# Graph attention with layer norm: the edge masks move from VectorE to GpSimd, one step ahead and as bytes

## The chip, the cores and the metric

The kernel runs on one core of a Trainium2 chip. The metric is the device time of one execution in microseconds (us). The engines are called PE (TensorE), DVE (VectorE), ACT (ScalarE), POOL (GpSimd) and SP (SyncE, which here only issues DMAs).

## The reference, cut to what matters

Eight graphs of 2048 nodes with 256 features each. `adj` is a 0/1 matrix of int32 for each graph, 16 MB each.

```
Wh = einsum('bnd,od->bno', x, W)
s1, s2 = Wh @ a[:256], Wh @ a[256:]
e = leaky_relu(s1[:, :, None] + s2[:, None, :], 0.2)
e = where(adj > 0, e, -9e15)
out = layernorm(x + softmax(e, -1) @ Wh)
```

## The kernel before

**Tiles and steps.** The rows of all graphs are cut into 128 tiles of 128 rows; four tiles are a group, 32 groups in all (4 for each graph). A step `s` is one tile: in it PE multiplies the 16 column tiles of weights of tile `s` with `v` (`L485`, `L487`, `L489`: 48 matmuls into `acc`), and prepares tile `s + 16` of the next graph (`ps_x`: transposed rows of x; `ps_w`: the product with W; ACT and DVE make `xT`, `dj`, `qc` and `v` from these). Steps -16 to -1 only prepare. The steps of a program are written out for the first two graphs and the last, and run in a loop over pairs of graphs between them.

**The masks.** A quad is a group's 512 rows by 512 columns of `adj`. SP loads it into one of four slots of `adj_q` (128 partitions, 2048 int32 each, 1 MB; `load_quad`, `L284`) once the quad four places before it has been made into a mask (`mask_ok`). `mask_quad` on DVE (`L701`, `L702`) turns the slot into one byte for each word: the fp8 code of -1.0 where there is an edge, 0 elsewhere, four bytes to a 32-bit word of `mask`. In step `s` DVE makes the mask of quad `s + 5`, and PE transposes that of quad `s + 4` into `ps_t` (`L436`, four transposes). `weights` (`L719`, four instructions) multiplies the bytes with max(`s1r`, `cq`), where the 32-bit words hold two f16 halves, and writes the weights `w` of a later step.

**Words and order.** `cq` (`L709`) copies four values of `words`. POOL makes `words` once in a group (`L384`, `L387`), behind ACT's `qc` of the group's last tile, and in each step the layer norm's small chain `ve`, `rs`, `nm`, `nb` (`L395` to `L402`), which waits for DVE's `mv` (`L685`) and for which ACT's `yb` (`L556`) waits. Every engine runs its instructions in the order in which they are written, held by semaphores; there is no scheduler.

**The start.** The first four quads (`first_masks`) are made in DVE's steps -11, -8, -4 and -2, and weighted (`first_quad`) in steps -10, -6, -3 and -1. The second row of s1 values goes out through DRAM (`s_rows`, `L580`, an ACT-issued DMA) and is read back by SP (`s1r`, `L302`); behind that read stand on SP's queue the next rows of x (`xg`, `L309`) and the quads 4 to 7 of `adj` (`L284`).

Of the kernel before, what the change touches and what calls it, by code (L numbers as in the profile page):

```python
# [37 lines left out]
ALU = mybir.AluOpType  # L38
# [3 lines left out]
F8 = mybir.dt.float8e4  # L42
I32 = mybir.dt.int32
U32 = mybir.dt.uint32
U8 = mybir.dt.uint8
# [22 lines left out]
def gat_kernel(nc, x, adj, W, a, out):  # L68
# [3 lines left out]
    R = 4  # L72
    GR = R * P
    GN = N // GR
    TQ = 4
    QC = TQ * P
# [12 lines left out]
    with ExitStack() as ctx:  # L89
# [6 lines left out]
        def sem(name):  # L96
            return ctx.enter_context(nc.semaphore(name))
# [54 lines left out]
        stored = [sem(f"stored{i}") for i in range(2)]  # L152
        mask_ok = sem("mask_ok")
        maskT_ps = sem("maskT_ps")
        w_ok = sem("w_ok")
# [67 lines left out]
        class At:  # L223


            def __init__(self, b, gp, gpar, c, par):
                self.b, self.gp, self.gpar, self.c, self.par = b, gp, gpar, c, par
                self.G = b * GN + gp * 2 + gpar
                self.s = self.G * 4 + c
                last = isinstance(b, int) and isinstance(gp, int)  # L230
                G = self.G if last else 0
                self.main = not (last and self.G < 0)
                self.after_first = not last or self.s > 0

                self.proj = not last or G + 4 < GROUPS
                self.xpose = not last or self.s + 17 < STEPS
                self.s1_out = not last or -3 <= G < GROUPS - 3

                self.split = not last or 0 <= G < GROUPS - 1
                self.row = last and self.s == -11  # L240
                self.first_masks = {-11: 1, -8: 2, -4: 3, -2: 4}.get(self.s) if last else None
                self.first_quad = {-10: 0, -6: 1, -3: 2, -1: 3}.get(self.s) if last else None
                self.mask = not last or TQ <= self.s + 5 < STEPS

# [124 lines left out]
        def _(pool):  # L369
# [5 lines left out]
            K = 3  # L375

            def group(b, gp, gpar, par):
                for c in range(4):
                    at = At(b, gp, gpar, c, par)
                    if c == 2 and at.proj:  # L380

# [4 lines left out]
                        wait(pool, hi_chain, at.G + 5)  # L386
                        nc.gpsimd.tensor_tensor(word_half[:, bass.ds(at.G * 4 + 16, 4), :, LOW],  # L387
                                                word_half[:, bass.ds(at.G * 4 + 16, 4), :, HIGH], four,
                                                ALU.subtract).then_inc(words_ok, 1)
# [228 lines left out]
        def _(dve):  # L618
# [78 lines left out]

            def mask_quad(slot, group_of, c):

                wait(dve, adj_in[slot], (group_of + 1) * 16)  # L700
                nc.vector.memset(spare[:, 4 + c:5 + c], 0.0)  # L701
                nc.vector.tensor_scalar(  # L702
                    mask[:].bitcast(F8)[:, slot * QC * R:(slot + 1) * QC * R].rearrange("p (j r) -> p r j", r=R),
                    adj_q[:, slot], 0, -1.0, ALU.is_gt, ALU.mult, saturate=False).then_inc(mask_ok, 1)

            def neighbours(c, first):
# [5 lines left out]
            def weights(c, m, slot, quad):  # L712
# [3 lines left out]
                nc.vector.memset(spare[:, 8 + c:9 + c], 0.0)  # L716
                edges = ps_t[c % 2][:].bitcast(F8)
                for j in range(TQ):
# [9 lines left out]
            def group(b, gp, gpar, par):  # L728
# [4 lines left out]
                for c in range(4):  # L733
# [3 lines left out]
                    rows = Finish(at)  # L737
                    if at.first_masks:
                        mask_quad(at.first_masks - 1, 0, c)
                    if at.mask:  # L740

                        slot, group_of = ((c + 1) % TQ, at.G + (c + 5) // TQ)
                        mask_quad(slot, group_of, c)
                    if rows.on:
# [146 lines left out]
```

## Time and profile before

| | us |
|---|---|
| median of 3 runs | 907.66 |
| lowest and highest | 906.27, 909.56 |
| profiled execution, its own time | 904.09 |
| its span, first to last instruction | 902.2 |
| mean granted PE clock of its full speed | 0.984 |

The span is what the trace covers; the profiled execution's own time holds 1.89 us around it and lies 3.57 us under the median. A busy PE in this profile is one with a matmul in flight.

### The profile page before, as it was taken

How to read it: one execution, taken by the hardware profiler on the slowest of the kernel's cores; microseconds unless marked ns; L12 is line 12 of the kernel's file. 1: busy time of each engine (PE TensorE's matmuls, PEld its weight loads, DVE VectorE, ACT ScalarE, POOL GpSimd, SP SyncE). 2: the span in 40 equal slices, each digit the busy share in tenths (PEclk: the TensorE clock that was granted, in tenths of full speed). 3: DMA queues.
4: the chain of work that ended last, by engine and by line, in shares of the span. 5: the costliest groups of instructions: out<-in, count | busy, mean ns of one | idle time of the engine just before them, and what ended most of it. 6: DMA issues, size and time to landing. Idle time of an engine off the chain costs nothing.

```text
span 902.2 us, 22694 instructions
## 1 busy us (share of the span) xinstructions
PE 866.8 (96%) x7700; PEld 766.1 (85%) x7700; DVE 770.8 (85%) x2005; ACT 238.7 (26%) x651; POOL 157.8 (17%) x582
## 2 busy tenths in 40 slices
PE   6579999999999999899999999989999999999996
PEld 4368888888888888788888888878888888888885
DVE  3778888989889899789899888889888998989962
ACT  5312222222232222232222322222322223211111
POOL 0011211112112121112121121111121211211111
PEclk9779999999999999999999999999999999999998
DMA  8399889897889988778987888977778997779600
GB/s 292 57 314 230 214 222 260 217 267 214 203 193 247 263 237 245 166 196 242 244 254 214 209 217 215 255 228 236 199 217 197 243 268 246 218 174 242 219 25 25
DMA packets 141030, 194.48 MB, mean 216 GB/s; under 512 B 21536, under 2 KB 71456, under 8 KB 140960
## 3 DMA queue, kind: packets, MB, share of 16 engines
q1 hardware_dynamic: 107168, 176.70, 72.7%
q10 hardware_dynamic: 33792, 16.85, 6.4%
q8 instruction: 44, 0.72, 0.3%
q14 instruction: 26, 0.21, 0.1%
HBM read 176.69 MB, written 16.84 MB: 215 GB/s over the span
## 4 chain that ended last, share of the span: by engine, by line
PE 93%; DVE 3%; issue 2%; ACT 1%; DMA 0%; DVEq 0%; POOL 0%; POOLq 0%; SPq 0%
PE acc L487 25%; PE acc L489 25%; PE acc L485 25%; PE ps_w L466 9%; PE ps_t L436 6%; PE ps_x L427 3%; DVE w L719 1%; DVE v L767 0%; DVE mask L702 0%; DVE xT L642 0%; DMA a_sb<-in_L_gnn_a 0%; ACT v L595 0%; PE acc L417 0%; ACT dj L589 0%; DVE st L679 0%
## 5 line engine op out<-in xcount | busy, mean ns | idle before, releaser
L487 PE MATMUL acc<-v,w 128*128 128x257 f16 x2048 | 562.9, 275 | 0.0
L485 PE MATMUL acc<-v,w 128*128 128x257 f16 x2048 | 558.4, 273 | 0.0
L489 PE MATMUL acc<-v,w 128*128 128x257 f16 x2048 | 556.4, 272 | 0.0
L719 DVE SCALAR_TENSOR_TENSOR w<-s1r,cq,ps_t 128x512 f32<-128x512 f32 x512 | 348.4, 742 | 0.2 <-DVE cq L709 0.2
L485 PEld LDWEIGHTS acc<-v,w 128*128 128x128 f16 x2048 | 198.4, 97 | 30.5
L489 PEld LDWEIGHTS acc<-v,w 128*128 128x128 f16 x2048 | 201.9, 99 | 26.1
L487 PEld LDWEIGHTS acc<-v,w 128*128 128x128 f16 x2048 | 199.1, 97 | 25.9
L702 DVE TENSOR_SCALAR mask<-adj_q 128x2048 fp8e4<-128x2048 int32 x128 | 176.7, 1380 | 4.7 <-issue 4.7
L556 ACT ACTIVATE yb<-yb,nb,rs 128x256 f32<-128x256 f32 x128 | 76.9, 601 | 290.0 <-POOL nb L402 290.0
L572 ACT ACTIVATE xT<-ps_x 128x256 f16<-128x256 f32 x128 | 49.0, 383 | 315.7 <-PE ps_x L427 315.6
L395 POOL TENSOR_TENSOR ve<-mv,consts 128x1 f32<-128x1 f32 x128 | 24.3, 190 | 523.5 <-DVE mv L685 523.1
L642 DVE SCALAR_TENSOR_TENSOR xT<-ps_x,xT 128x256 f16<-128x256 f32 x129 | 54.5, 423 | 69.6 <-ACT xT L572 61.7
L466 PE MATMUL ps_w<-wt_hl,xT 128*128 128x259 f16 x768 | 112.3, 284 | 0.0
L466 PEld LDWEIGHTS ps_w<-wt_hl,xT 128*128 128x128 f16 x768 | 77.5, 101 | 10.8
L436 PE MATMUL ps_t<-ident,mask 128*128 128x128 f32 x512 | 78.3, 276 | 5.9 <-DVE mask L702 5.9
L398 POOL TENSOR_TENSOR rs<-ve,consts 128x1 f32<-128x1 f32 x128 | 70.2, 549 | 12.0
L767 DVE SCALAR_TENSOR_TENSOR v<-ps_w,dj,v 128x257 f32 (+1 forms) x128 | 61.6, 482 | 8.9 <-ACT v L595 8.9
L436 PEld LDWEIGHTS ps_t<-ident,mask 128*128 128x128 f32 x512 | 60.9, 142 | 8.9 <-issue 5.7
L673 DVE SCALAR_TENSOR_TENSOR yb<-acc,rd,xr 128x256 f32<-128x256 f32 x128 | 60.9, 476 | 1.0
L595 ACT ACTIVATE v<-ps_w,dj 128x257 f32 (+1 forms) x128 | 61.2, 478 | 0.6 <-issue 0.3
L427 PE MATMUL ps_x<-ident,xg 128*128 128x128 f32 x242 | 47.9, 280 | 11.6 <-DMA xg<-in_x 7.4
L679 DVE BATCH_NORM_STATS2 st<-yb 128x6 f32<-128x256 f32 x128 | 54.7, 427 | 0.2
(57 smaller groups left out, 277.1 us busy)
## 6 DMA issues: line engine op xcount, KB each, us to landing
adj_q<-in_adj SPq DMA_DIRECT2D x128, 1024.0 KB, 10.3
xr<-in_x SPq DMA_DIRECT2D x34, 512.0 KB, 12.7
out_y<-yb ACTq DMA_DIRECT2D x32, 512.0 KB, 9.4
xg<-in_x SPq DMA_DIRECT2D x31, 512.0 KB, 5.1
s1r<-s_rows SPq DMA_DIRECT2D x31, 256.0 KB, 4.2
s_rows<-words ACTq DMA_DIRECT2D x32, 2.0 KB
w_sb<-in_L_gnn_W SPq DMA_DIRECT2D x1, 256.0 KB, 2.6
a_sb<-in_L_gnn_a SPq DMA_DIRECT2D x1, 2.0 KB, 2.5
```

Source lines behind the costliest of these rows:

```text
L398: nc.gpsimd.tensor_tensor(rs[:, i:i + 1], ve[:, i:i + 1], consts[:, 1:2], ALU.pow).then_inc(pool_chain, 1)
L427: mm = pe.transpose(ps_x[:, kb * P:(kb + 1) * P], rows[:, u // 4, u % 4, kb * P:(kb + 1) * P], ident[:])
L436: mm = pe.transpose(ps_t[c % 2][:, i * P:(i + 1) * P], mask[:, t * P:(t + 1) * P], ident[:])
L466: mm = pe.matmul(ps_w[c % 2][:, 0:NM], xT[:, c % 2, xp, kb, :], wt_hl[:, wp, kb, :], start=(kb == 0 and xp + wp == 0), stop=(kb == KB - 1 ...
L485: mm = pe.matmul(out, w_half[:, gpar, t, HIGH, c * P:(c + 1) * P], v[:, par, t, HI, 0:DV], start=(t == 0), stop=False)
L487: mm = pe.matmul(out, w_half[:, gpar, t, HIGH, c * P:(c + 1) * P], v[:, par, t, LO, 0:DV], start=False, stop=False)
L489: mm = pe.matmul(out, w_half[:, gpar, t, LOW, c * P:(c + 1) * P], v[:, par, t, HI, 0:DV], start=False, stop=(t == NT - 1))
L556: nc.scalar.activation(yb[:, slot, c], yb[:, slot, c], ACT.Identity, bias=nb[:, c % 2:c % 2 + 1], scale=rs[:, c % 2:c % 2 + 1]).then_inc(o ...
L595: nc.scalar.activation(vt[:, HI, 0:DV], bank[:, NX:NX + DV], ACT.Identity, scale=dj[:, i:i + 1]).then_inc(hi_ok, 1)
L702: nc.vector.tensor_scalar(mask[:].bitcast(F8)[:, slot * QC * R:(slot + 1) * QC * R].rearrange("p (j r) -> p r j", r=R), adj_q[:, slot], 0, ...
L719: last = nc.vector.scalar_tensor_tensor(out=w[:, slot, c * TQ + j], in0=s1r[:, slot], scalar=cq[:, c % 2, j:j + 1], in1=edges[:, j * GR:(j ...
L767: nc.vector.scalar_tensor_tensor(out=vt[:, LO, 0:DV], in0=ps_w[i][:, NX:NX + DV], scalar=dj[:, i:i + 1], in1=vt[:, HI, 0:DV], op0=ALU.mult ...
```

## The change

POOL makes the masks, in the step before: in step `s` the mask of quad `s + 6`, at the head of its step, ahead of `words` and of the norm's chain. It writes bytes 1 and 0 (`U8`) in place of the fp8 codes of -1.0 and 0. `weights` on DVE reads them as `U8`. As the sign of the weights changes, the low half of `words` is computed the other way round. The first four masks are made in POOL's steps -12, -11, -8 and -4. A semaphore `turn`, on which nobody waits, stands between the two waits and the mask. The waiting of SP on `mask_ok` and of PE on `mask_ok` is as it was.

```diff
-                self.first_masks = {-11: 1, -8: 2, -4: 3, -2: 4}.get(self.s) if last else None
+                self.first_masks = {-12: 1, -11: 2, -8: 3, -4: 4}.get(self.s) if last else None
-                self.mask = not last or TQ <= self.s + 5 < STEPS
+                self.mask = not last or TQ <= self.s + 6 < STEPS
...
+            def mask_quad(slot, group_of, turned):
+
+                wait(pool, adj_in[slot], (group_of + 1) * 16)
+                wait(pool, maskT_ps, turned)
+                pool.sem_inc(turn, 1)
+                nc.gpsimd.tensor_scalar(
+                    mask[:].bitcast(U8)[:, slot * QC * R:(slot + 1) * QC * R].rearrange("p (j r) -> p r j", r=R),
+                    adj_q[:, slot], 0, 1.0, ALU.is_gt, ALU.mult).then_inc(mask_ok, 1)
...
+                    if at.first_masks:
+                        mask_quad(at.first_masks - 1, 0, 0)
+                    if at.mask:
+
+                        mask_quad((c + 2) % TQ, at.G + (c + 6) // TQ, at.s + 3)
...
-            def mask_quad(slot, group_of, c):
-
-                wait(dve, adj_in[slot], (group_of + 1) * 16)
-                nc.vector.memset(spare[:, 4 + c:5 + c], 0.0)
-                nc.vector.tensor_scalar(
-                    mask[:].bitcast(F8)[:, slot * QC * R:(slot + 1) * QC * R].rearrange("p (j r) -> p r j", r=R),
-                    adj_q[:, slot], 0, -1.0, ALU.is_gt, ALU.mult, saturate=False).then_inc(mask_ok, 1)
-
-                edges = ps_t[c % 2][:].bitcast(F8)
+                edges = ps_t[c % 2][:].bitcast(U8)
```

On POOL at the start, before: the words of two groups stand next to each other.

```order
L384 TENSOR_TENSOR words<-qc,down 128x8 [waits ext_ok,consts_ok]
L387 TENSOR_TENSOR words<-words,qc 128x8 [waits hi_chain]
L384 TENSOR_TENSOR words<-qc,down 128x8 [waits ext_ok]
L387 TENSOR_TENSOR words<-words,qc 128x8 [waits hi_chain]
L384 TENSOR_TENSOR words<-qc,down 128x8 [waits ext_ok]
```

The same place after the change, from the first words to the fourth; `mask` is the instruction that was DVE's.

```order
L399 TENSOR_TENSOR words<-qc,down 128x8 [waits ext_ok,consts_ok]
L402 TENSOR_TENSOR words<-qc,words 128x8 [waits hi_chain]
L383 TENSOR_SCALAR mask<-adj_q 128x4x512 [waits adj_in0]
L383 TENSOR_SCALAR mask<-adj_q 128x4x512 [waits adj_in1]
L399 TENSOR_TENSOR words<-qc,down 128x8 [waits ext_ok]
L402 TENSOR_TENSOR words<-qc,words 128x8 [waits hi_chain]
L383 TENSOR_SCALAR mask<-adj_q 128x4x512 [waits adj_in2]
L399 TENSOR_TENSOR words<-qc,down 128x8 [waits ext_ok]
L402 TENSOR_TENSOR words<-qc,words 128x8 [waits hi_chain]
L383 TENSOR_SCALAR mask<-adj_q 128x4x512 [waits adj_in3]
L383 TENSOR_SCALAR mask<-adj_q 128x4x512 [waits adj_in0,maskT_ps]
L399 TENSOR_TENSOR words<-qc,down 128x8 [waits ext_ok]
```

Two masks now stand between the first and the second words, and the fourth words stand behind the mask of quad 4 (`adj_in0` for the second time). On DVE before, around the first mask, from step -12's last instructions to the first weights:

```order
L767 SCALAR_TENSOR_TENSOR v<-ps_w,dj,v 128x257 [waits hi_ok]
L701 MEMSET spare 128x1 [waits adj_in0]
L702 TENSOR_SCALAR mask<-adj_q 128x4x512
L642 SCALAR_TENSOR_TENSOR xT<-ps_x,xT 128x256 [waits xT_hi_ok]
L767 SCALAR_TENSOR_TENSOR v<-ps_w,dj,v 128x257 [waits hi_ok]
L642 SCALAR_TENSOR_TENSOR xT<-ps_x,xT 128x256 [waits xT_hi_ok]
L767 SCALAR_TENSOR_TENSOR v<-ps_w,dj,v 128x257 [waits hi_ok]
L709 TENSOR_SCALAR cq<-words 128x4 [waits words_ok]
```

The same place after:

```order
L768 SCALAR_TENSOR_TENSOR v<-ps_w,dj,v 128x257 [waits hi_ok]
L657 SCALAR_TENSOR_TENSOR xT<-ps_x,xT 128x256 [waits xT_hi_ok]
L768 SCALAR_TENSOR_TENSOR v<-ps_w,dj,v 128x257 [waits hi_ok]
L657 SCALAR_TENSOR_TENSOR xT<-ps_x,xT 128x256 [waits xT_hi_ok]
L768 SCALAR_TENSOR_TENSOR v<-ps_w,dj,v 128x257 [waits hi_ok]
L716 TENSOR_SCALAR cq<-words 128x4 [waits words_ok]
```

The memset and the mask are gone from DVE and the rest keeps its order. On POOL in the steady part after the change, one step with words and the head of the next; before, the same rows stand there without the two masks:

```order
L383 TENSOR_SCALAR mask<-adj_q 128x4x512 [waits adj_in0,maskT_ps]
L399 TENSOR_TENSOR words<-qc,down 128x8 [waits ext_ok]
L402 TENSOR_TENSOR words<-qc,words 128x8 [waits hi_chain]
L410 TENSOR_TENSOR ve<-mv,consts 128x1 [waits bn_ok]
L413 TENSOR_TENSOR rs<-ve,consts 128x1 [waits pool_chain,o_ok]
L415 TENSOR_TENSOR nm<-mv,rs 128x1 [waits pool_chain]
L417 TENSOR_TENSOR nb<-consts,nm 128x1 [waits pool_chain]
L383 TENSOR_SCALAR mask<-adj_q 128x4x512 [waits adj_in1,maskT_ps]
```

Each mask stands right behind the `nb` of the step before it, and ahead of the next `ve`, or of the next words where a group has them.

## Rows read from the trace of the kernel before

**Rows 1.** The profile's page: busy us of each engine, share of the span, instructions.

```profile
PE 866.8 (96%) x7700; PEld 766.1 (85%) x7700; DVE 770.8 (85%) x2005; ACT 238.7 (26%) x651; POOL 157.8 (17%) x582
```

**Rows 2.** Windows: length, then busy us of PE, PEld, DVE, ACT, POOL; clock; DMA.

```profile
100.00:400.00 300.00, 297.37 (x2687) 264.70 (x2686) 267.36 (x696) 82.44 (x224) 54.85 (x202) 1.00 0.85 225
400.00:850.00 450.00, 447.45 (x4044) 398.32 (x4042) 404.89 (x1044) 117.38 (x309) 82.54 (x304) 1.00 0.83 227
```

**Rows 3.** Waits of the whole run (us in total, times, longest): the steady part's stalls.

```profile
PEld ps_t L436 <- issue: 5.7, 2, 2.9
PE ps_t L436 <- DVE mask L702: 5.9, 3, 2.6
```

**Rows 4.** Timeline at the first of these stalls (start, us, engine, line).

```profile
366.05 1.38 DVE L702 TENSOR_SCALAR mask<-adj_q 128x2048 fp8e4<-128x2048 int32 x1
...
376.27 0.65 PE L436 MATMUL ps_t<-ident,mask 128*128 128x128 f32 x4 [2.63 <-DVE mask L702]
```

**Rows 5.** Groups by line (busy us, mean ns of one, then idle before).

```profile
L702 DVE TENSOR_SCALAR mask<-adj_q 128x2048 fp8e4<-128x2048 int32 x128 | 176.7, 1380 | 4.7 <-issue 4.7
...
L402 POOL TENSOR_TENSOR nb<-consts,nm 128x1 f32<-128x1 f32 x128 | 24.2, 189 | 10.0
...
L387 POOL TENSOR_TENSOR words<-words,qc (+1 forms) x32 | 6.6, 206 | 4.9 <-POOL words L384 4.3
...
L372 POOL TENSOR_SCALAR_AFFINE_SELECT ident<-ident 128x128 f32<-128x128 f32 x1 | 0.3, 292 | 0.2 <-POOL ident L370 0.2
```

**Rows 6.** Timeline of one steady step, POOL, ACT and DVE.

```profile
406.98 0.19 POOL L402 TENSOR_TENSOR nb<-consts,nm 128x1 f32<-128x1 f32 x1
...
409.13 1.38 DVE L702 TENSOR_SCALAR mask<-adj_q 128x2048 fp8e4<-128x2048 int32 x1
...
410.38 0.38 ACT L572 ACTIVATE xT<-ps_x 128x256 f16<-128x256 f32 x1 [2.58 <-PE ps_x L427]
...
411.53 0.16 DVE L709 TENSOR_SCALAR cq<-words 128x4 f32 x1
...
412.37 0.19 POOL L395 TENSOR_TENSOR ve<-mv,consts 128x1 f32<-128x1 f32 x1 [5.21 <-DVE mv L685]
```

**Rows 7.** Timeline where a group's words are made.

```profile
369.08 0.21 POOL L384 TENSOR_TENSOR words<-qc,down 128x8 f32 x1 [4.68 <-ACT qc L591]
```

**Rows 8.** Timeline of the start, steps -12 to -7.

```profile
16.43 0.21 POOL L387 TENSOR_TENSOR words<-words,qc 128x8 f16<-128x8 f16 x1
...
18.18 1.37 DVE L702 TENSOR_SCALAR mask<-adj_q 128x2048 fp8e4<-128x2048 int32 x1
...
19.69 0.49 ACT L595 ACTIVATE v<-ps_w,dj 128x257 f16<-128x257 f32 x1
...
21.05 0.26 ACT L589 ACTIVATE dj<-ps_w,consts 128x1 f32<-128x1 f32 x1 [0.29 <-PE ps_w L466]
...
22.27 0.16 DVE L709 TENSOR_SCALAR cq<-words 128x4 f32<-128x4 f32 x1
...
26.19 0.38 ACT L572 ACTIVATE xT<-ps_x 128x256 f16<-128x256 f32 x1 [2.98 <-PE ps_x L427]
...
27.24 0.41 DVE L642 SCALAR_TENSOR_TENSOR xT<-ps_x,xT 128x256 f16<-128x256 f32 x1
...
28.44 0.40 ACTq L580 DMA_DIRECT2D s_rows<-words  x1
```

**Rows 9.** SP's waits of the whole run: the read of the s1 rows.

```profile
SPq L302 <- DMA s_rows<-words: 29.6, 2, 28.2
```

**Rows 10.** Timeline of the start, steps -2 to 0.

```profile
48.88 0.66 PE L427 MATMUL ps_x<-ident,xg 128*128 128x128 f32 x2 [7.41 <-DMA xg<-in_x]
...
51.03 1.37 DVE L702 TENSOR_SCALAR mask<-adj_q 128x2048 fp8e4<-128x2048 int32 x1 [4.71 <-issue]
...
51.36 1.08 POOL L384 TENSOR_TENSOR words<-qc,down 128x8 f16<-128x8 f32 x1 [16.65 <-ACT qc L591]
...
52.45 1.12 PE L436 MATMUL ps_t<-ident,mask 128*128 128x128 f32 x4 [0.76 <-DVE mask L702]
```

More of the change, by code:

```diff
@@ L153, in gat_kernel @@
         mask_ok = sem("mask_ok")
+        turn = sem("turn")
         maskT_ps = sem("maskT_ps")
@@ L386, in group @@
                         wait(pool, hi_chain, at.G + 5)
-                        nc.gpsimd.tensor_tensor(word_half[:, bass.ds(at.G * 4 + 16, 4), :, LOW],
-                                                word_half[:, bass.ds(at.G * 4 + 16, 4), :, HIGH], four,
+                        nc.gpsimd.tensor_tensor(word_half[:, bass.ds(at.G * 4 + 16, 4), :, LOW], four,
+                                                word_half[:, bass.ds(at.G * 4 + 16, 4), :, HIGH],
                                                 ALU.subtract).then_inc(words_ok, 1)
@@ L737, in group @@
                     rows = Finish(at)
[L738 to L743, printed above, removed]
                     if rows.on:
```

## The prediction

> **What bounds the kernel now.** I read the page first: PE is busy for 866.8 of 902.2 us and DVE for 85% [rows 1]. Such a share is a mean over stages, so the windows come next: from 100 to 400 us PE is busy for 297.37 of 300, and from 400 to 850 us for 447.45 of 450, at the full clock [rows 2]. The steady part is PE's alone; what is taken off DVE there can bring at most the 2.63 and 2.55 us that are missing. The waits say that both are single stalls of the mask's transposes `ps_t`, put down to DVE's mask [rows 3] (the third of these waits, 0.76 us, lies at the start). But PE transposes quad `s + 4` while DVE makes `s + 5`: what was transposed at 376.27 us had been made at 366.05 [rows 4], nine microseconds before, and the weight loads of the same two stalls are put down to issue, 5.7 us [rows 3]. These are the two points where the loop over pairs of graphs starts again, and a loop still starts again after the change. I count them as staying.
>
> So PE's missing time is at the start, and there the timeline is to be followed step by step [rows 8 to 10].
>
> **The steady part: how long may POOL take?** The change removes 128 masks of 1380 ns from DVE, each with a memset [rows 5]. PE does not wait for DVE there, so this is worth nothing by itself. It adds 128 masks on POOL. The trace has no such operation there, so I call its length X. In a step POOL's chain ends with `nb` at 407.17 us (406.98 + 0.19) and the next `ve` comes at 412.37, after 5.21 us of waiting for DVE's `mv` [rows 6]. The mask stands just in this gap. Where words are made, POOL waits 4.68 us for ACT's `qc` first [rows 7]. So up to X = 4.7 nothing behind the mask is late. Between 4.7 and 5.2 only the words are, once in a group; DVE waits for these only where a new graph's weights begin, and PE works a step behind the weights. If a single mask is late, `ve` and `nb` are late and then ACT's `yb`; ACT has 2.58 us idle before its next `xT` [rows 6], which covers it. Above 5.2 every step is longer, and nothing covers that (a rival, below).
>
> The mask of quad `s + 6` ends at 407.17 + X and PE wants it at the start of its step `s + 2`, more than a step later. SP's next load of the slot waits for it. Before, DVE made the same quad's mask from 409.13 to 410.51 [rows 6]; so for X = 3.3 slots come free as before, and for less sooner. A quad must have landed 2 us earlier than before (407.17 against 409.13); DVE waited for one in no step but the first [rows 5, 10], and a late one meets the same slack as a late mask. I cost the loads at nothing.
>
> **X, from both sides.** The nearest in kind is POOL's select over one tensor, 128 elements in 292 ns [rows 5]. Against one element in 189 ns (`nb`) that is 0.81 ns for an element, so X = 0.19 + 2048 x 0.81 = 1.85 us at least; the mask has two operations, reads int32 and writes every fourth byte. The dearest row for an element is `words`, eight elements in 206 ns with two tensors read: (206 - 189) / 7 = 2.4 ns, so X = 5.1 us at most. I take 3.0, near the geometric middle and nearer to the select. Spans on POOL are rough, so these bounds are soft.
>
> The Trainium skill (GPSIMD Engine Reference, Performance versus the Vector engine) speaks against the move: it gives 4497 ns for an add of two fp32 tensors of 2048 elements on GpSimd against 2293 on VectorE, and calls VectorE the place for elementwise work. No row here shows such an add. With X = 4.5 by that figure, an estimate, the steady part would still fit and the sum below would come to +5.9 us; that is the first rival.
>
> **The start.** Three terms.
>
> First, DVE's masks at 18.18 and 25.98 us no longer hold up `xT`. Behind the first, ACT is busy with `v` until 20.18 (19.69 + 0.49) and then has an `xT` of 0.38, so its next `dj` can move from 21.05 to 20.6: 0.45 us gained, not 1.4. Behind the second, DVE's `xT` at 27.24 could start when ACT's is done, 26.19 + 0.38 = 26.6: 0.65 us [rows 8]. Together 1.1 us. They reach the end through one chain: `s_rows` goes out at 28.44 behind this `xT` [rows 8], SP waits 28.2 us of its time for it to land [rows 9], and only behind that wait does it issue `xg`, for which PE waits 7.41 us until 48.88, and quad 4 of `adj`, which DVE waits for until 51.03 [rows 10]. The later two masks of DVE at the start fall into that wait and bring nothing.
>
> Second, the lock. At 51.36 us POOL's `words` takes 1.08 us in place of 0.21 [rows 8, 10] and ends at 52.44, where the DVE mask that began at 51.03 ends (52.40): POOL stood still while DVE ran a tensor_scalar between two places in SBUF. After the change the parts are swapped. POOL's first mask can start at 16.64, behind the first words (its quad had landed by 18.18, when DVE began on it), and the second right behind it; they end at 16.64 + X and 16.64 + 2X. DVE's `cq` at 22.27, now 0.45 earlier at 21.8 [rows 8], is such a tensor_scalar, of four elements, and behind it stand the weights and all `xT` of DVE. With X = 3.0 the second mask ends at 22.64 and `cq` is 0.84 us late; below X = 2.6 nothing is; at X = 5.1 it is 5.0 us.
>
> The skill's page SBUF — State Buffer (Who interferes with whom) has a rule for this: VectorE in a two-port mode and GpSimd take a shared pair of ports for a whole instruction and the second one waits. The 1.08 us agree. No row shows the direction that the change makes; without it the sum would be 0.84 us smaller.
>
> The weights' own instructions (`L719`) read one tensor from SBUF and one from PSUM, and I expect neither a lock nor another price for bytes of another code in them.
>
> Third, at quad 4 the mask itself is on the path: it starts when the quad lands and PE's `ps_t` follows at once (51.03 + 1.38, then 52.45 [rows 10]). This grows by X - 1.38 = 1.62 us. The fourth words now stand behind this mask, and behind them the weights of quad 3; PE needs these only after 36 matmuls of its first tile, which covers the delay of some 2 us.
>
> **The sum.** 1.62 + 0.84 - 1.1 = +1.4 us for X = 3.0. The profiled execution would take 904.09 + 1.4 = 905.5 us. The median of the runs lies 3.57 us above it, so I set 907.66 + 1.4 = 909.1. By the bounds: X = 1.85 gives 0.47 - 1.1 = -0.6 us; X = 5.1 gives 3.72 + 5.0 - 1.1 = +7.6 us. If quad 4 lands earlier than 51.03 less the gain, PE can start as soon as its own work is done: 1.1 + 0.76 = 1.9 us gained at the most, 905.8. The tail behind the last tile has no mask and stays.
>
> A difference of 0.3%, 2.7 us, is about what a measurement of this kernel can tell from no change: three runs lie between 906.27 and 909.56.
>
> **The rivals.**
>
> *The start pays for a slow mask.* X between some 3.4 and 5.1, with the lock: the second mask delays `cq` by 16.64 + 2X - 21.8 and the mask on the path adds X - 1.38. The sum passes +2.7 us at X = 3.4 and reaches +7.6: 911 to 915 us. For it: two operations and a conversion, against a row with one; against it: the lock is shown for the other direction only, and without it even X = 5.1 costs 2.6.
>
> *POOL becomes the bound.* This is the one that makes it clearly slower. From X = 5.2 on the mask does not fit between `nb` and `ve`, and each step is longer by X - 5.2, some 120 times over: at X = 6.0, 0.8 x 120 = +96 us and with the start's share some 1010 us. For it: no row bounds X safely, and X = 5.1 by `words` is just under the gap. Against it: the select row says a third of that.
>
> *The stalls of the loop go.* If the two stalls of 2.6 us were DVE's mask after all, as the wait's name says, they go with it: -5.2, and with -0.6 at the start some 902 us. For it: the row's name, as the view puts a wait down to what came last. Against it: the mask wanted was made in the step before [rows 4], and PE's weight loads name issue.
>
> **Chances and range.** The forecast (within 2.7 us of before): 0.64. The slow start: 0.16. POOL the bound: 0.12. The stalls gone: 0.08. So faster 0.08, same 0.64, slower 0.28. The forecast's own range is 905 to 910.5 us (its bounds -1.9 and +2.7, with the runs' spread). For 8 in 10 I take in the slow start up to 915, and 904 below for the spread of runs; POOL the bound and most of the stalls are left out.
>
> **What would show it.** Right: POOL's mask of about 3 us, placed between `nb` and `ve` with `ve` still waiting for `mv`; PE at 447 us of 450 in the steady window; both stalls of `ps_t` at the loop's turn still there, now beside no mask of DVE; `cq` at the start ending with POOL's second mask; the first tile of PE 0 to 2 us later than before. The prediction fails if X is above 5.2 (then `ve` waits for nothing and PE waits for masks in every step), if POOL's masks make DVE's weights (`L719`) longer, or if `adj` lands too late for a mask that is made a step earlier.

## The result, and the profile after

The changed kernel takes 1270.76 us (median of 4 runs, 1268.84 to 1273.21) against 908.41 us (4 runs, 906.27 to 909.56) before: the ratio is 1.3995, with an interval of 1.3963 to 1.4027. It is 40% slower, far above the predicted range; the rival in which POOL becomes the bound is what happened.

The profiled execution took 1268.84 us with a span of 1266.9, against 904.09 and 902.2. Its page, busy time of each engine as in [rows 1]:

```profile
PE 965.1 (76%) x7700; PEld 804.0 (63%) x7700; DVE 1155.7 (91%) x1749; ACT 223.2 (18%) x651; POOL 1131.6 (89%) x710
```

PE has fallen from 96% to 76% and POOL has risen from 17% to 89%. DVE has lost 256 instructions (a mask and a memset, 128 times) and yet shows 385 us more: much of what counts as busy there is an instruction being held up. So the page alone would name DVE as the bound; the chain of work that ended last says otherwise:

```profile
POOL 56%; issue 19%; DVE 18%; PE 3%; POOLq 2%; DMA 2%; ACT 0%; SPq 0%; DVEq 0%
```

The window of the steady part (columns as in [rows 2], where PE worked for 447.45 us of 450):

```profile
400.00:850.00 450.00, 352.90 (x2820) 294.20 (x2820) 421.61 (x635) 81.46 (x235) 414.18 (x259) 0.92 0.59 159
```

The groups by line that answer to [rows 5]: the mask on POOL, and DVE's instructions that share the time with it.

```profile
L383 POOL TENSOR_SCALAR mask<-adj_q 128x2048 uint8<-128x2048 int32 x128 | 976.9, 7633 | 16.7 <-issue 8.1
L716 DVE TENSOR_SCALAR cq<-words 128x4 f32 (+1 forms) x128 | 623.6, 4872 | 46.3 <-POOL words L402 46.3
L726 DVE SCALAR_TENSOR_TENSOR w<-s1r,cq,ps_t 128x512 f32<-128x512 f32 x512 | 348.5, 744 | 1.2 <-issue 1.0
L694 DVE BATCH_NORM_STATS2 st<-yb 128x6 f32<-128x256 f32 x128 | 340.6, 2661 | 1.0 <-issue 0.8
```

One mask takes 7.63 us on POOL, against 1.38 on DVE and against the 3.0 us that I had taken for it. DVE's `cq`, four elements, has gone from 0.16 to 4.87 us, and `st`, which stands behind it and overlaps it, from 0.43 to 2.66. The weights (L726) are as long as before.

The waits (us in total, times, longest):

```profile
PE ps_t L451 <- POOL mask L383: 274.9, 125, 4.9
...
POOL ve L410 <- DVE mv L700: 61.2, 107, 3.9
...
ACT yb L571 <- POOL nb L417: 949.8, 128, 9.1
```

PE waits for a mask in 125 of 128 steps, where before it did so three times [rows 3]. The loads of `adj` are not what is late: POOL waited for a quad twice in the whole run, 5.4 us in all, both times at the start. One steady step, POOL and DVE with PE's transposes, shows how (start, length, engine, line, and idle time before):

```profile
593.70 7.63 POOL L383 TENSOR_SCALAR mask<-adj_q 128x2048 uint8<-128x2048 int32 x1
...
595.96 5.39 DVE L716 TENSOR_SCALAR cq<-words 128x4 f32 x1
...
601.39 0.66 PE L451 MATMUL ps_t<-ident,mask 128*128 128x128 f32 x4 [1.23 <-POOL mask L383]
601.42 0.18 DVE L700 BATCH_NORM_AGGREGATE mv<-st 128x2 f32<-128x6 f32 x1
601.68 0.19 POOL L410 TENSOR_TENSOR ve<-mv,consts 128x1 f32<-128x1 f32 x1 [0.35 <-DVE mv L700]
...
602.86 0.19 POOL L417 TENSOR_TENSOR nb<-consts,nm 128x1 f32<-128x1 f32 x1
603.67 7.63 POOL L383 TENSOR_SCALAR mask<-adj_q 128x2048 uint8<-128x2048 int32 x1 [0.62 <-issue]
```

The mask fills the gap between `nb` and `ve` [rows 6] and overflows it. DVE's `cq` begins at 595.96 and ends at 601.35, just when the mask does (601.33). Behind it `mv` is late, so POOL, done with the mask, still waits 0.35 us before `ve`.

**Where the 364.7 us of span went.** POOL's mask of quad 7 starts at 78.29 us, before it was 67.14 on DVE: 11.2 us for the start. From there the last mask, 120 steps on, starts at 1224.25, against 860.1: a step of 9.549 us in place of 6.608, which is 352.9 us. (These 11.2 us already hold the masks of quads 4 to 6 at POOL's pace.) The tail behind the last mask's start takes 42.7 us against 42.1. PE's granted clock is 0.92 in the window against 1.00 before, where it has 97 us idle against 2.55; it lies off the bound, and I give it no price of its own.

### The profile page after: what moved, and what is told of

Its sections match the earlier page's. It is cut to its first block, busy times and chain, and to the rows that moved or that the text cites. A ratio compares the mean times of both kernels' runs of the same rounds, so it can differ in the third digit from the quotient of the medians.

```text
span 1266.9 us, 22718 instructions
## 1 busy us (share of the span) xinstructions
PE 965.1 (76%) x7700; PEld 804.0 (63%) x7700; DVE 1155.7 (91%) x1749; ACT 223.2 (18%) x651; POOL 1131.6 (89%) x710
## 4 chain that ended last, share of the span: by engine, by line
POOL 56%; issue 19%; DVE 18%; PE 3%; POOLq 2%; DMA 2%; ACT 0%; SPq 0%; DVEq 0%
POOL mask L383 48%; DVE cq L716 11%; DVE w L726 4%; POOL rs L413 4%; POOL nm L415 1%; POOLq L248 1%; POOL ve L410 1%; DVE yb L688 1%; DMA s_rows<-words 1%; PE acc L502 1%; PE acc L504 1%; PE acc L500 1%; DMA adj_q<-in_adj 1%; POOL nb L417 1%; DVE v L768 1%
## 5 line engine op out<-in xcount | busy, mean ns | idle before, releaser
L383 POOL TENSOR_SCALAR mask<-adj_q 128x2048 uint8<-128x2048 int32 x128 | 976.9, 7633 | 16.7 <-issue 8.1
L716 DVE TENSOR_SCALAR cq<-words 128x4 f32 (+1 forms) x128 | 623.6, 4872 | 46.3 <-POOL words L402 46.3
L502 PE MATMUL acc<-v,w 128*128 128x257 f16 x2048 | 578.7, 283 | 0.0
L500 PE MATMUL acc<-v,w 128*128 128x257 f16 x2048 | 576.6, 282 | 0.0
L504 PE MATMUL acc<-v,w 128*128 128x257 f16 x2048 | 570.2, 278 | 0.0
L726 DVE SCALAR_TENSOR_TENSOR w<-s1r,cq,ps_t 128x512 f32<-128x512 f32 x512 | 348.5, 744 | 1.2 <-issue 1.0
L694 DVE BATCH_NORM_STATS2 st<-yb 128x6 f32<-128x256 f32 x128 | 340.6, 2661 | 1.0 <-issue 0.8
L451 PE MATMUL ps_t<-ident,mask 128*128 128x128 f32 x512 | 98.7, 324 | 274.9 <-POOL mask L383 274.9
L500 PEld LDWEIGHTS acc<-v,w 128*128 128x128 f16 x2048 | 205.9, 101 | 37.6
L504 PEld LDWEIGHTS acc<-v,w 128*128 128x128 f16 x2048 | 207.8, 101 | 32.5
L502 PEld LDWEIGHTS acc<-v,w 128*128 128x128 f16 x2048 | 205.8, 100 | 32.8
L481 PE MATMUL ps_w<-wt_hl,xT 128*128 128x259 f16 x768 | 133.7, 321 | 0.0
L481 PEld LDWEIGHTS ps_w<-wt_hl,xT 128*128 128x128 f16 x768 | 87.0, 113 | 18.5
L413 POOL TENSOR_TENSOR rs<-ve,consts 128x1 f32<-128x1 f32 x128 | 71.7, 560 | 12.1
L410 POOL TENSOR_TENSOR ve<-mv,consts 128x1 f32<-128x1 f32 x128 | 24.3, 190 | 61.2 <-DVE mv L700 61.2
L442 PE MATMUL ps_x<-ident,xg 128*128 128x128 f32 x242 | 54.4, 312 | 5.4 <-DVE xT L657 3.6
```

The lines of the kernel that those rows point to most:

```text
L383: nc.gpsimd.tensor_scalar(mask[:].bitcast(U8)[:, slot * QC * R:(slot + 1) * QC * R].rearrange("p (j r) -> p r j", r=R), adj_q[:, slot], 0, ...
L413: nc.gpsimd.tensor_tensor(rs[:, i:i + 1], ve[:, i:i + 1], consts[:, 1:2], ALU.pow).then_inc(pool_chain, 1)
L451: mm = pe.transpose(ps_t[c % 2][:, i * P:(i + 1) * P], mask[:, t * P:(t + 1) * P], ident[:])
L481: mm = pe.matmul(ps_w[c % 2][:, 0:NM], xT[:, c % 2, xp, kb, :], wt_hl[:, wp, kb, :], start=(kb == 0 and xp + wp == 0), stop=(kb == KB - 1 ...
L500: mm = pe.matmul(out, w_half[:, gpar, t, HIGH, c * P:(c + 1) * P], v[:, par, t, HI, 0:DV], start=(t == 0), stop=False)
L502: mm = pe.matmul(out, w_half[:, gpar, t, HIGH, c * P:(c + 1) * P], v[:, par, t, LO, 0:DV], start=False, stop=False)
```

## Experiments

The leading theory is that POOL's throughput sets the step: a mask of 7.63 us and the chain from `ve` to `nb` on one engine. The rival is that the lock does it: each mask holds DVE's `cq`, thus `mv`, thus POOL's next step. And behind either stands the question why X is 7.6 and not 3. The kernel before was run beside each: median 910.79 us (23 runs) for the first four below, 906.50 (17 runs) for the next four, 906.05 (one run) for the last.

**What makes the mask long.** The kernel before, with eleven POOL instructions behind its end that write into buffers nobody reads any more; a part of the edit (`far` is every fourth byte, `near` adjacent bytes, `wide` fp32):

```diff
+            nc.gpsimd.tensor_scalar(far, src, 0, 1.0, ALU.is_gt, ALU.mult)
+            nc.gpsimd.tensor_scalar(near, flat, 0, 1.0, ALU.is_gt, ALU.mult)
+            nc.gpsimd.tensor_scalar(far, src, 0, None, ALU.is_gt)
...
+            nc.gpsimd.tensor_copy(far, src)
+            nc.gpsimd.tensor_copy(wide, flat)
+            nc.gpsimd.tensor_tensor(wide, flat.bitcast(F32), flat.bitcast(F32), ALU.add)
```

> The kernel before, and behind its last tile eleven instructions on POOL with 128 partitions, each waiting for the one ahead; they write to memory that nobody reads any more. In order: the mask as in the change (7.63 us there); the same over half the columns; the same with the bytes written next to each other; with the comparison alone; with f32 written in place of bytes; from f32 to f32; from f32 to f32 with the comparison alone; a copy from int32 to every fourth byte; a copy from int32 to bytes next to each other; a copy from int32 to f32; an add of two f32 tensors. If the length of the mask is a price for each element of this operation, the first takes 7.6 us with DVE idle and the half 3.8. Theory A, two operations cost: the comparison alone takes about half. Theory B, the bytes or their spacing cost: the form with bytes next to each other or with f32 written is near 2 us. Theory C, a tensor_scalar has this price whatever it reads and writes: all of them are near 7.6 us and only the copies are cheap, near 2 us.

The timeline behind the kernel's end, POOL's eleven instructions and one of DVE:

```profile
906.29 7.62 POOL L414 TENSOR_SCALAR mask<-adj_q 128x2048 uint8<-128x2048 int32 x1
...
906.40 4.65 DVE L827 TENSOR_TENSOR all_ok<-all_ok 128x1 f32<-128x1 f32 x1
...
913.99 3.91 POOL L416 TENSOR_SCALAR mask<-adj_q 128x1024 uint8<-128x1024 int32 x1
917.99 7.08 POOL L418 TENSOR_SCALAR mask<-adj_q 128x2048 uint8<-128x2048 int32 x1
925.15 5.90 POOL L420 TENSOR_SCALAR mask<-adj_q 128x2048 uint8<-128x2048 int32 x1
931.13 7.09 POOL L422 TENSOR_SCALAR w<-adj_q 128x2048 f32<-128x2048 int32 x1
938.31 7.08 POOL L424 TENSOR_SCALAR w<-adj_q 128x2048 f32<-128x2048 f32 x1
945.48 5.37 POOL L426 TENSOR_SCALAR w<-adj_q 128x2048 f32<-128x2048 f32 x1
950.91 2.45 POOL L428 CAST mask<-adj_q 128x2048 uint8<-128x2048 int32 x1
953.42 1.90 POOL L430 CAST mask<-adj_q 128x2048 uint8<-128x2048 int32 x1
955.38 1.90 POOL L432 CAST w<-adj_q 128x2048 f32<-128x2048 int32 x1
957.36 3.60 POOL L434 TENSOR_TENSOR w<-adj_q 128x2048 f32<-128x2048 f32 x1
```

The mask takes the same 7.62 us here, and half of it 3.91 (L416), where no other engine computes any more: it isn't contention. Beside the first mask the kernel's last work still ran; one product of DVE in it, of a single element, took 4.65 us (0.16 in the kernel before) and ended 2.9 us ahead of the mask. Writing adjacent bytes instead of every fourth saves 0.54 (L418); int32 or bytes in place of fp32 make no difference (L418, L422, L424); leaving out the multiplication saves 1.72 (L420). What costs is the form: a tensor_scalar with the comparison alone, fp32 to fp32, is still 5.37 us, while a copy with the same conversion and the same spaced bytes is 2.45, and without the spacing 1.90. So neither the conversion, nor the spacing, nor the second operation explains X.

**The lock taken away.** `cq` made by a reduction over one element, which gives the same value, in place of a product with 1:

```diff
-                return link(nc.vector.tensor_scalar(cq[:, c % 2], words[:, bass.ds((first + c) * TQ, TQ), 1],
-                                                    1.0, None, ALU.mult))
+                return link(nc.vector.tensor_reduce(cq[:, c % 2], words[:, bass.ds((first + c) * TQ, TQ), 1:2],
+                                                    AX_X, ALU.max))
```

> The changed kernel, but DVE copies cq by a reduce over one element in place of a tensor_scalar, in the hope that it takes no lock against POOL. Theory POOL: the period is what POOL does one after the other, 7.63 for the mask and some 1.4 for the chain and the words; the lock only makes mv come 0.3 us late, so the median falls from 1270 to 1215 to 1235 us and PE still waits for masks. Rival, the lock: DVE stands still behind each mask (cq takes 4.87 us in place of 0.16) and that sets the period; without it the kernel comes to 1000 us or less. Both expect cq back under 0.3 us if the reduce takes no lock.

1238.89 us, ratio 1.3601 (1.3578 to 1.3624; 3 rounds), just above the 1215 to 1235 expected for POOL's throughput and far from the rival's 1000. `cq` by line, two masks of the timeline, and the waits:

```profile
L716 DVE TENSOR_REDUCE cq<-words 128x4 f32 (+1 forms) x128 | 18.9, 147 | 55.6 <-POOL words L402 55.6
```

```profile
602.02 7.64 POOL L383 TENSOR_SCALAR mask<-adj_q 128x2048 uint8<-128x2048 int32 x1
609.61 0.19 POOL L410 TENSOR_TENSOR ve<-mv,consts 128x1 f32<-128x1 f32 x1
...
611.07 7.64 POOL L383 TENSOR_SCALAR mask<-adj_q 128x2048 uint8<-128x2048 int32 x1
```

```profile
PE ps_t L451 <- POOL mask L383: 242.7, 121, 9.3
...
POOL ve L410 <- DVE mv L700: 29.2, 14, 4.7
```

`cq` is free again at 0.15 us, `ve` waits for `mv` in 14 steps in place of 107 and follows the mask at once, and yet PE waits as often as before. From quad 7's mask (83.31 us) to the last (1194.11) a step is 9.257 us: without the lock 0.292 us less, 35 us over 120 steps, a tenth of the loss. The other nine tenths are throughput.

**A shorter piece on POOL.** POOL makes two rows of four of each quad (1024 elements), DVE the other two, with a semaphore of its own (`RP` is 2):

```diff
                 nc.gpsimd.tensor_scalar(
-                    mask[:].bitcast(U8)[:, slot * QC * R:(slot + 1) * QC * R].rearrange("p (j r) -> p r j", r=R),
-                    adj_q[:, slot], 0, 1.0, ALU.is_gt, ALU.mult).then_inc(mask_ok, 1)
+                    mask[:].bitcast(U8)[:, slot * QC * R:(slot + 1) * QC * R].rearrange("p (j r) -> p r j", r=R)[:, 0:RP],
+                    adj_q[:, slot, 0:RP], 0, 1.0, ALU.is_gt, ALU.mult).then_inc(mask_ok, 1)
...
+            def mask_rest(slot, group_of, c):
+                    adj_q[:, slot, RP:R], 0, 1.0, ALU.is_gt, ALU.mult).then_inc(mask_dve, 1)
```

> The changed kernel, but POOL makes two of a quad's four rows (at its place in step s for quad s + 6) and DVE the other two, at the head of step s for quad s + 5, where it made the whole mask before. Theory POOL without a lock that matters: a mask of some 3.85 us fits into the gap of 5.2 us and the time is that of before, 905 to 915 us. Theory lock: DVE's own half mask cannot start until POOL's is done, and the next chain on POOL starts only behind DVE's mv; 3.85 + 0.75 + some 2.1 from mask to mv + 1.36 = about 8.0 us a step, 120 x 1.4 = +165, about 1070 us.

913.88 us, ratio 1.0033 (1.0019 to 1.0046; 3 rounds). Nearly the whole loss is gone. The group of POOL's half, the steady window, and DVE's half beside POOL's in the timeline:

```profile
L388 POOL TENSOR_SCALAR mask<-adj_q 128x1024 uint8<-128x1024 int32 x128 | 503.7, 3936 | 31.2 <-DMA adj_q<-in_adj 19.9 <-issue 8.1
```

```profile
400.00:850.00 450.00, 447.19 (x4041) 398.14 (x4040) 370.58 (x1046) 119.13 (x316) 350.96 (x373) 1.00 0.85 224
```

```profile
404.01 3.93 POOL L388 TENSOR_SCALAR mask<-adj_q 128x1024 uint8<-128x1024 int32 x1
...
405.55 0.77 DVE L723 TENSOR_SCALAR mask<-adj_q 128x1024 uint8<-128x1024 int32 x1
```

3.94 us fit between `nb` and `ve`, and PE is at 447.19 of 450 us again, so the threshold exists and lies above 3.94. That a POOL mask always holds DVE to its end is refuted: DVE's half began 1.5 us into POOL's and was done in 0.77 us, 1.6 us before POOL's ended. But halves hold DVE as well, at other moments: the longest `cq` of this run took 1.33 us.

**The bytes alone.** The kernel before with its masks still on DVE, but as bytes of 1 and 0:

```diff
-                    mask[:].bitcast(F8)[:, slot * QC * R:(slot + 1) * QC * R].rearrange("p (j r) -> p r j", r=R),
-                    adj_q[:, slot], 0, -1.0, ALU.is_gt, ALU.mult, saturate=False).then_inc(mask_ok, 1)
+                    mask[:].bitcast(U8)[:, slot * QC * R:(slot + 1) * QC * R].rearrange("p (j r) -> p r j", r=R),
+                    adj_q[:, slot], 0, 1.0, ALU.is_gt, ALU.mult).then_inc(mask_ok, 1)
...
-                edges = ps_t[c % 2][:].bitcast(F8)
+                edges = ps_t[c % 2][:].bitcast(U8)
```

> The kernel before, with bytes of 1 and 0 made by DVE in place of the fp8 codes, read as bytes by the weights, and the low half of words the other way round: one part of the change alone. Every theory that I hold: the same time as before within 0.3%, with masks of 1.38 us and weights of 0.74. If the bytes cost DVE anything, the mask or the weights are longer.

911.60 us, ratio 1.0005 (0.9995 to 1.0014; 5 rounds); DVE's mask takes 1381 ns and the weights 743, as before. The bytes cost nothing, and all of the loss is the engine.

**Two halves, both on POOL.** The same amount of work on POOL, in two instructions of 1024 elements:

```diff
-                    adj_q[:, slot], 0, 1.0, ALU.is_gt, ALU.mult).then_inc(mask_ok, 1)
+                nc.gpsimd.tensor_scalar(rows[:, 0:2], adj_q[:, slot, 0:2], 0, 1.0, ALU.is_gt, ALU.mult)\
+                  .then_inc(half, 1)
+                nc.gpsimd.tensor_scalar(rows[:, 2:4], adj_q[:, slot, 2:4], 0, 1.0, ALU.is_gt, ALU.mult)\
+                  .then_inc(mask_ok, 1)
```

> The changed kernel, but POOL makes a quad's mask in two instructions of 1024 elements each, one behind the other, so that X is 2 x 3.9 = 7.8 us. In the run with half the rows on POOL a mask of 1024 elements held up neither cq (0.16 us inside one) nor a half mask of DVE (0.77), while the mask of 2048 holds cq to its end. Theory size: an instruction of 1024 elements does not hold DVE, so cq is 0.16 us, mv is there in time, and the period is that of the run with the reduce and a little more: 1245 to 1265 us. Rival, the other operand: what DVE read there merely did not collide; then cq is again some 2 to 5 us and the time 1275 to 1295.

1256.72 us, ratio 1.3852 (1.3804 to 1.3901; 3 rounds). The times of `cq` in ns (shortest, median and longest, then the first and the last start in us and the forms), and one of them beside its half mask:

```profile
L719 DVE TENSOR_SCALAR cq<-words x128: 156/158/1310, 22.4 to 1215.7; 128x4 f32 x96, 128x4 f32<-128x4 f32 x32
```

```profile
601.62 3.93 POOL L385 TENSOR_SCALAR mask<-adj_q 128x1024 uint8<-128x1024 int32 x1 [0.63 <-issue]
...
603.51 0.16 DVE L719 TENSOR_SCALAR cq<-words 128x4 f32 x1
```

The same `cq`, the same operation on POOL for about the same total time, but cut in two: `cq` takes its 0.16 us in the midst of the first half. That a half of 1024 elements does not hold DVE, as the theory and my reading of the run with half the rows had it, is too strong, though: the longest `cq` took 1.31 us. One that was held:

```profile
1132.26 3.91 POOL L387 TENSOR_SCALAR mask<-adj_q 128x1024 uint8<-128x1024 int32 x1
...
1135.17 1.01 DVE L719 TENSOR_SCALAR cq<-words 128x4 f32<-128x4 f32 x1
```

This `cq` began 2.91 us into a half and ended with it (1136.18 and 1136.17). By the trace 119 `cq` began inside a half. The five in its first 0.63 us ended 1.06 us behind its start, the 109 between 1.29 and 2.50 us took 0.16 us, and the five from 2.63 us on ended with the half. So a half holds `cq` too, in its first part and in its last, and `cq` mostly falls between. In the changed kernel 118 `cq` began inside a mask, 1.43 us behind its start or later, and all of them ended with it, also those at moments at which a half lets them through. The cut thus opens a free stretch in which `cq` mostly comes; size alone is not shown as the reason.

With `cq` free in nearly all steps the kernel is still nearly as slow as with the reduction: from quad 7's first half (85.79 us) to the last (1210.3) a step is 9.37 us. Throughput, again.

**A cheap form on POOL.** The mask as a plain conversion from int32 to bytes. The comparison with zero is left out, so this rests on `adj` holding only 0 and 1:

```diff
-                nc.gpsimd.tensor_scalar(
+                nc.gpsimd.tensor_copy(
                     mask[:].bitcast(U8)[:, slot * QC * R:(slot + 1) * QC * R].rearrange("p (j r) -> p r j", r=R),
-                    adj_q[:, slot], 0, 1.0, ALU.is_gt, ALU.mult).then_inc(mask_ok, 1)
+                    adj_q[:, slot]).then_inc(mask_ok, 1)
```

> The changed kernel, but the mask is a copy from int32 to bytes (2.45 us on POOL behind the run of the kernel before); it leaves out the comparison with 0 and rests on adj being 0 or 1. This tries the prediction's account at an X inside its bounds: 2.45 - 1.38 on the path at quad 4, no delay of cq at the start (the second mask ends at 16.64 + 4.9 = 21.5), 1.1 us gained at DVE: 0.0 us, so within 0.3% of before, PE busy for 447 us of 450. Rival: masks on POOL cost in every step for another reason than their length (the lock, later loads); then the time is 930 us or more.

909.52 us, ratio 1.0028 (1.0009 to 1.0046; 5 rounds). POOL's instruction takes 2.50 us on average. The steady window and PE's waits:

```profile
400.00:850.00 450.00, 447.39 (x4043) 398.29 (x4042) 322.95 (x907) 118.15 (x313) 253.89 (x373) 1.00 0.85 229
```

```profile
PE ps_x L442 <- DMA xg<-in_x: 11.3, 2, 10.8
...
PE ps_t L451 <- issue: 5.1, 2, 2.6
```

With X near the 3.0 that I had taken, the steady part is what the prediction said: 447.39 of 450 us, and the two stalls of `ps_t` at the loop's turn are still there with no mask on DVE at all, now put down to issue. The kernel is a little slower than before, not a little faster, and the difference is at the start: the first tile begins at 60.6 us in place of 54.9, which is all that the two spans differ by (907.9 and 902.2). PE waits 10.8 us at once for `xg`, where it waited 7.41 [rows 10]; but the profile of the bytes made by DVE has the same 10.8 us, and that kernel's time is the one of before. So this wait is not shown to come from the masks' place.

**Between the two.** The comparison alone, without the multiplication:

```diff
-                    adj_q[:, slot], 0, 1.0, ALU.is_gt, ALU.mult).then_inc(mask_ok, 1)
+                    adj_q[:, slot], 0, None, ALU.is_gt).then_inc(mask_ok, 1)
```

> The changed kernel, but with the comparison alone in the mask (5.90 us on POOL, no second operation). The prediction's rule, X - 5.2 for 120 steps, gives +84 us and some 7 at the start: 995 to 1010 us. The rule as the changed kernel's trace has it, a period of X + 0.31 for the wait for mv + 1.35 for the chain + 0.11 for words = 7.67 against 6.61 us, gives +127 and some 7: 1035 to 1050 us.

1060.32 us, ratio 1.1689 (1.1648 to 1.1730; 3 rounds); PE's wait for masks:

```profile
PE ps_t L451 <- POOL mask L383: 131.3, 114, 10.5
```

A mask takes 5.92 us, and from quad 7's (74.06) to the last (1019.0) a step is 7.875 us: the mask and 1.96 us. In the changed kernel it is 9.549 - 7.633 = 1.92, the same within 0.04. The point from which POOL is the bound is then 6.608 less some 1.94, X = 4.7 us with the lock, and not 5.2 (an estimate; no run lies between X = 3.94 and 5.92); by 5.2 this kernel would have come to 995 to 1010 us. It came out above that, and a little above the band for the other rule too.

**The start's queue.** PE's missing time of the kernel before lies at the start, behind SP's wait for `s_rows` [rows 9]. This is the kernel before (masks on DVE) with the two loads and `xg` of group -1 put ahead of that wait in SP's order:

```diff
+                if static and G == -1:
+                    load_quad(G + 2, 0, 1)
+                    load_quad(G + 2, 1, 2)
+                    sp.wait_ge(xT_ps, G * 4 + 16)
+                    sp.dma_start(xg[:, (gpar + 1) % 2], x_rows(G + 5)).then_inc(x_in[(gpar + 1) % 2], 16)
...
-                if not static or -1 <= G <= GROUPS - 5:
+                if not static or 0 <= G <= GROUPS - 5:
```

> The kernel before, with SP's queue in another order at the start: quads 4 and 5 of adj and the next rows of x are issued ahead of the read of the second s1 row, behind which they stood. The prediction says that PE's wait for these rows (7.41 us) and DVE's for quad 4 (4.71 us) come from that place in the queue. If so, PE's first tile starts 4 to 8 us earlier and the time falls by 0.4 to 0.9%. Rival: the loads are late for their own sake (many at once), or another wait of the start takes the place; then less than 2 us are gained.

900.80 us, ratio 0.9932 (0.9905 to 0.9959; 5 rounds): 0.4 to 1.0% faster than the kernel before. Its timeline at the places of [rows 10]:

```profile
45.30 0.69 PE L432 MATMUL ps_x<-ident,xg 128*128 128x128 f32 x2 [3.30 <-DVE xT L647]
...
45.56 1.38 DVE L707 TENSOR_SCALAR mask<-adj_q 128x2048 fp8e4<-128x2048 int32 x1
...
50.28 0.10 PEld L490 LDWEIGHTS acc<-v,w 128*128 128x128 f16 x1
```

PE no longer waits for `xg` (0.3 us in all), quad 4's mask is made at 45.56 in place of 51.03, and the first tile begins 4.6 us earlier (54.87 before). So the chain at the start was read rightly, and it was worth more (906.50 to 900.80 us) than the 1.9 us that I had given the masks' new place at the most.

**Which operations are dear.** Other operations behind the kernel's end, as in the first experiment; the edit in its core:

```diff
+            nc.gpsimd.tensor_scalar(wide, flat.bitcast(F32), 1.0, None, ALU.mult)
+            nc.gpsimd.tensor_scalar(wide, flat.bitcast(F32), 1.0, 1.0, ALU.mult, ALU.add)
...
+            nc.gpsimd.tensor_scalar(wide[:, 0:QC], flat.bitcast(F32)[:, 0:QC], 0, 1.0, ALU.is_gt, ALU.mult)
+            nc.gpsimd.affine_select(out=wide, in_=flat.bitcast(F32), compare_op=ALU.not_equal, fill=1.0, base=0, pattern=[[-1, 4 * QC]], channel_multiplier=1)
```

> The kernel before, and behind its last tile on POOL seven instructions with 128 partitions, in order: a multiplication of 2048 f32 by a constant; an addition; both in one instruction; a maximum; the smaller of int32 and 1 written to every fourth byte (which is the mask, where adj has no negative entry); comparison and multiplication of 512 f32; the prediction's select at 2048 elements in place of 128. The comparison alone took 5.37 us from f32 to f32 and the second operation 1.71 more. Theory comparison: it is the comparison that is dear; the multiplication and the addition alone take about 2 us, both together 3.7, and the minimum 2.5. Theory form: any one operation by a constant costs POOL 5.4 us at 2048 elements and two 7.1; then all but the select are near 5.4 to 7.1 (a quarter of 7.08 for 512 elements, and a fixed part under 0.3). Both expect the select at 1.9 us if its price for an element holds at this size.

```profile
906.08 5.40 POOL L413 TENSOR_SCALAR w<-adj_q 128x2048 f32<-128x2048 f32 x1
...
917.02 1.90 POOL L417 TENSOR_SCALAR w<-adj_q 128x2048 f32<-128x2048 f32 x1
...
924.45 5.89 POOL L421 TENSOR_SCALAR mask<-adj_q 128x2048 uint8<-128x2048 int32 x1
930.43 1.94 POOL L423 TENSOR_SCALAR w<-adj_q 128x512 f32<-128x512 f32 x1
932.52 1.89 POOL L425 TENSOR_SCALAR_AFFINE_SELECT w<-adj_q 128x2048 f32<-128x2048 f32 x1
```

A product with a constant (L413) costs 5.40 us like the comparison, and so do a sum and a maximum (5.38 and 5.36); the minimum written to spaced bytes (L421) takes 5.89, like the comparison written there (5.90). So the theory that the comparison is what is dear fails. The select over 2048 elements takes 1.89 us, just what its small row [rows 5] had given, 1.85. So the scaling by elements was sound and the row was of the wrong form. The theory by form fails in one place: a product and a sum in one instruction (L417) take 1.90 us, less than the product alone, where it expected some 7.1.

## Why the prediction was wrong, point by point

**The step that failed: "X, from both sides".** I took 3.0 us, with 1.85 as "at least" and 5.1 as "at most"; it measured 7.63. The lower end was a select, which indeed costs 0.9 ns for an element, but a tensor_scalar with a comparison and a product costs 3.7 (7.63 us for 2048). The upper end was a difference between instructions of one and eight elements, `words` and `nb`, with two tensors read; an add of two tensors over 2048 elements measured 3.60 us here, so that row put even its own form too high (5.1 against 3.60), and nothing tied it to the mask's. Neither end was a bound; I called them soft and then let the chances rest on them: 0.12 for X above 5.2.

The Trainium skill (GPSIMD Engine Reference, Performance versus the Vector engine) gives 4497 ns for such an add. The run shows 3600 at the same size, and the measurement decides; but the Trainium skill's advice, that elementwise work belongs to VectorE, is what the 7.63 against 1.38 us bear out, by a factor of 5.5.

**"Above 5.2 every step is longer": right in kind, too generous.** By that rule X = 7.633 would add 120 x 2.43 = 292 us in the steady part; 353 came. Of the 61 us that it missed, 35 are the lock: `cq` ends with the mask, so `mv` can't come before it, and POOL pays the wait for `mv` on top (removed in the run with the reduction). I had reckoned with the lock at the start and not in the steady part. So the sign that I had named for this rival, `ve` waiting for nothing, came out only in part: PE waited for masks in nearly every step, but `ve` still waited for `mv` in 107. The other 26 us, 0.21 us a step, are what POOL does besides: the run without the lock takes 7.64 + 1.62 us a step, where a step with no words takes the 1.40 that [rows 6] leave beside the gap. The words once a group, 8.1 us of issue ahead of masks and 9 remaining waits for `mv` (8.8 us; the other 5 of the 14 lie outside this stretch) stand in it; I haven't split it further.

**The start: the lock was right in its direction and wrong in its length.** Two of the start's lines, of the changed kernel:

```profile
16.71 15.21 POOL L383 TENSOR_SCALAR mask<-adj_q 128x2048 uint8<-128x2048 int32 x2
...
22.10 2.26 DVE L716 TENSOR_SCALAR cq<-words 128x4 f32<-128x4 f32 x1
...
51.44 7.61 POOL L383 TENSOR_SCALAR mask<-adj_q 128x2048 uint8<-128x2048 int32 x1 [3.47 <-DMA adj_q<-in_adj]
...
59.11 1.11 PE L451 MATMUL ps_t<-ident,mask 128*128 128x128 f32 x4 [4.95 <-POOL mask L383]
```

`cq` is held by a POOL mask, which no row of before showed in this direction. But it ends at 24.36, with the first of the two masks (16.71 + 7.6 = 24.3) and not with the second: DVE gets in between the two. At quad 4 the mask stands on the path as said, and PE's transposes follow it at 59.11 in place of 52.45: 6.7 us, of which X - 1.38 = 6.25. The gain of 1.1 us that was to come from DVE's freed time did not show: in the copy kernel, where X - 1.38 = 1.1 us on the path should just have cancelled it, the whole was 0.1 to 0.5% slower. Landings at the start differ between executions by more than that gain (the first tile began at 59.5 us in the kernel with bytes on DVE, at 54.87 before, with no difference between their medians), so no profiled execution here can confirm or refute it.

The Trainium skill (SBUF — State Buffer, Who interferes with whom) has the second of the two engines wait for a whole instruction of the other. The changed kernel agrees for masks of 2048 elements, as far as `cq` shows it (4.87 us on average; all 118 that began inside a mask ended with it). The runs with 1024 elements agree only for the ends of the instruction: between some 1.3 and 2.3 us behind the start of POOL's half, `cq` took 0.16 us and DVE's own half mask its 0.77. The measurement decides.

**What held.** The mask stands between `nb` and `ve`. PE did not wait for DVE in the steady part, so what DVE lost brought nothing. The stalls of the loop's turn stayed (copy kernel: 5.1 us, twice). The bytes cost nothing, and the weights are 744 ns against 742. With X below the threshold the kernel is where it was within 0.3% or so (0.28% and 0.33% slower in the two runs), and above it each step pays, as the runs with X = 5.92 and 7.63 show.

**Open.** What sets the stretches in which a POOL instruction holds DVE. A half of 1024 elements has a free stretch in its midst; the mask of 2048 held every `cq` that came from 1.43 us on to its end, yet let DVE's one-element product go 2.9 us before it. I tried no size between, and no run moves `cq` about inside one instruction. Why a product and a sum together are cheaper than a product alone. And what made the runs with X = 2.5 and 3.9 some 0.3% slower: most of the time is at the start, but I didn't separate landings from lock.

## What to carry to other kernels

An operation that moves to another engine is priced by a row of the same form on that engine, at a similar size; a row of another form is no bound, in either direction, and where there is none the operation can be hung behind the kernel's end and measured in one run before anything is argued from it. Before moving work off an engine that nobody waits for, ask what it can bring (here 2.6 us at most in each steady window) against what happens when the new engine's gap is overrun (120 steps, each paying in full). A gap that is measured as waiting time is the room for the new work only if the thing waited for does not itself get later through that work.

## What the runs showed of the hardware

- On POOL a tensor_scalar with one operation by a constant takes 5.36 to 5.40 us over 128x2048 fp32 elements, whichever of four operations it was, and 7.08 with a comparison and a product, but 1.90 with a product and a sum; a cast from int32 takes 1.90, a select 1.89, an add of two tensors 3.60. Over 512 elements the comparison and the product took 1.94.
- Spaced bytes as output cost some 0.55 us more than adjacent ones for 2048 elements, both in the tensor_scalar (7.62 against 7.08) and in the cast (2.45 against 1.90).
- A POOL tensor_scalar of 1024 elements (3.9 us) held a tensor_scalar of DVE over four elements in its first and last part, and not between: one that began up to 0.63 us behind its start ended 1.06 us behind it, one from 1.29 to 2.50 us took 0.16, one from 2.63 us on ended with it. A reduction over one element in its place was not held by masks of 7.64 us (0.15 us).
- An engine that is held by another shows as busy: DVE's busy share rose to 91% in a kernel in which it had less to do.
- The mean granted clock of TensorE over 400 to 850 us, as a share of 2.4 GHz, was lower where it had less to do: 1.00 where PE worked 447 us of 450, 0.98 at 395, 0.92 to 0.94 at 353 to 358. From 100 to 400 us the order is not kept: 0.95 at 229 us of 300 in the changed kernel, 0.93 at 245 in the run with the reduction.
